# Scores of an autocorrelation block multiplied for 128 mirrored lags, with a second copy of x for the queries

## The chip, the cores and the metric

The kernel runs on one core of a Trainium2 chip. The metric is the device time of one execution in microseconds (us). The kernel before takes 552.41 us, the median of 3 runs (552.38 to 552.47).

## What is computed

```python
x = x + tanh(g_xattn) * autocorrelation(layernorm(x), ctx, ctx)     # 8 heads of 128 columns, L = 256
x = x + tanh(g_ffn) * ffn(layernorm(x))

def autocorrelation(q, k, v):                # per head, along the 256 rows
    corr = ifft(fft(q) * conj(fft(k))).real  # a score for each of 256 lags and each column
    w, idx = top_k(corr, 11)                 # 11 best lags of each column
    w = softmax(w)
    return sum(w[i] * v[min(idx[i] + pos, L - 1)] for i in range(11))

def ffn(x):                                  # W is 1024 x 1024, 16 experts of rank 16
    return x @ W.T + b + sum(probs[e] * (x @ A[e].T) @ B[e].T for e in range(16))
```

x and ctx are 8 x 256 x 1024 in float32.

## The kernel before

The work is cut into 16 units, two for each of the 8 batches: a unit is 512 of the 1024 columns (`HALF`), handled as 4 tiles of 128 (`TILES`), and all 256 rows. Fourier transforms are products with tables of sines and cosines. Rows come in pairs: the two rows of a pair lie in the same partition, so that a sum and a difference (a fold) separate the even and the odd part before a product of half the size.

For a unit u the steps are, with the engine that does each:

- ScalarE takes the first layer norm's sums (`row_sums`, `row_squares`) of the rows of x, GpSimd makes scale and shift (`query_scales`), ScalarE normalizes (`normalize_queries`), GpSimd folds (`fold_queries`).
- TensorE makes the spectra of the queries (`query_spectra`, into the PSUM tile `tq_ps`), and of the values (`even_values` and `odd_values`, into `vo_ps`, each copied away by ScalarE). ctx is folded and split into a rounded and a rest part ahead of it (`fold_values`, `round_values`, `rest_of_values`).
- VectorE multiplies the spectra (`score_products`, `score_sums`), and TensorE turns them back into scores (`scores`): per tile two products of 256 columns, added in PSUM, again in `tq_ps`. ScalarE copies them to `corr` (`copy_scores`, counted by `c_evac`).
- VectorE finds the 11 largest of 256 lags per column (`first_tops`, `top_differences`, `last_tops`), ScalarE takes exponents (`top_exps`, `top_logs`, `all_exps`), VectorE keeps those chosen (`choose`), GpSimd folds them (`fold_weights`).
- TensorE transposes them (`turn_weights`, into `xw_ps`) and transforms them (`even_weights`, `odd_weights`); VectorE multiplies with the values' spectra (`even_products`, `odd_products`, `product_sums`); TensorE transforms back (`outputs`, into `vo_ps`), and VectorE adds the result to x (`add_outputs`) and takes statistics for the second norm (`layer_stats`).

The FFN goes over 16 blocks j of 128 rows: ScalarE normalizes (`normalize_rows`), TensorE transposes (`turn_rows`, into `tq_ps`), the block is split into a rounded part (`round_rows`) and a rest (`rest_of_rows`, VectorE), and TensorE multiplies (`ffn_rounded`, then `ffn_rest`, into `fo_ps`). VectorE adds (`add_ffn`), and SyncE stores.

Before all this the expert weights are multiplied into W in 16 steps over all engines (`prepare_weights(0)` to `(15)`), between the first units' steps. The rooms of A and B are those of `xhat`, `gbias` and the last tile of x: the bias, and the rows of the batch that lies there, are loaded only when TensorE has done all 16 (`after_weights`), and `normalize_rows(0)` first scales that bias (`scale_bias`).

There is no scheduler at run time: each engine has one queue, whose order is written out by hand in its block, with waits on semaphores (L327 to L442 for TensorE, L572 to L755 for ScalarE, L886 to L1086 for VectorE, L1160 to L1251 for GpSimd, L172 to L204 for the loads and stores of SyncE). From unit 3 on the orders repeat as a loop: in one turn k TensorE has the weights and the outputs of unit k, the spectra and scores of unit k + 2, and block k - 3 of the FFN. x lies in a ring of four tiles (`RING`), one per batch, from which both the queries are read and to which the outputs are added.

Of the kernel before, what the change touches and what calls it, by code (L numbers as in the profile page):

```python
# [8 lines left out]
ALU = mybir.AluOpType  # L9
ACT = mybir.ActivationFunctionType  # L10
# [11 lines left out]
RING = 4  # L22
# [6 lines left out]
QC, QS, OC, OS, IDENT = range(0, 5 * P, P)  # L29
# [3 lines left out]
SC, SS = 0, L  # L33
EC, ES, OSIN, OCOS = range(2 * L, 2 * L + 4 * P, P)
INVERSE = 2 * L + 4 * P
# [8 lines left out]
def build(nc, x, ctx_kv, v_last, g_attn, g_ffn, W, bias, A, B, probs, table, value_table, inverse, out):  # L44
    with ExitStack() as ctx:
# [17 lines left out]

        xr = sb("xr", [P, RING, 2, D])
        qh = sb("qh", [P, 2, HALF])
# [38 lines left out]
        pB = xr[:, 3, :, :]  # L104
# [9 lines left out]
        ld_v, ld_vl = ([sem(f"{n}{b}") for b in range(BATCH)] for n in ("ld_v", "ld_vl"))  # L114
# [10 lines left out]
        qp_done, qs_done, c_full, c_evac = (sem(n) for n in ("qp_done", "qs_done", "c_full", "c_evac"))  # L125
        top_step, rel_done, top_summed, bias_done, fold_step = (sem(n) for n in ("top_step", "rel_done", "top_summed",
# [20 lines left out]
        def _(sp):  # L147
# [24 lines left out]
            first_rows(0)  # L172
# [17 lines left out]
            for k in range(0, 8):  # L190
                store(k)
                if k % 2 == 0:
                    load_values((k + 8) // 2)
            store(8)
            store(9)
            store(10)
            store(11)
            store(12)
            store(13)
            store(14)  # L200
# [6 lines left out]
        def _(pe):  # L207
# [52 lines left out]
            def scores(u, read, count):  # L260
# [20 lines left out]
            def even_weights(u, read, count):  # L281
                pe.wait_ge(read, count)
                mm(xw_ps[:, 0, :], tab[:, QC:QC + P], wfold[:, 0, :], start=True, stop=True)  # L283
                mm(xw_ps[:, 1, :], tab[:, QS:QS + P], wfold[:, 1, :], start=True, stop=True).then_inc(we_full, 1)
# [41 lines left out]

            even_values(0)  # L327
            prepare_weights(0)
            odd_values(0, ve_evac, 1)
            query_spectra(0)  # L330
            prepare_weights(1)
            prepare_weights(2)
            scores(0, qp_done, 2)
            prepare_weights(3)
            prepare_weights(4)
            even_values(1, vo_evac, 1)
            query_spectra(1, c_evac, 1)
            odd_values(1, ve_evac, 2)
            prepare_weights(5)
            scores(1, qp_done, 4)  # L340
            prepare_weights(6)
            prepare_weights(7)
            turn_weights(0)
            even_weights(0, wf_done, 1)
            prepare_weights(8)
            prepare_weights(9)
            odd_weights(0, p2e_done, 2)
            even_values(2, vo_evac, 2)
            query_spectra(2, c_evac, 2)
            odd_values(2, ve_evac, 3)  # L350
            prepare_weights(10)
            outputs(0, vo_evac, 3)
            scores(2, qp_done, 6)
            turn_weights(1, p2o_done, 2)
            prepare_weights(11)
            even_weights(1, wf_done, 2)
            prepare_weights(12)
            prepare_weights(13)
            odd_weights(1, p2e_done, 4)
            even_values(3, x1_step, 3)  # L360
            odd_values(3, ve_evac, 4)
            query_spectra(3, c_evac, 3)
            outputs(1, vo_evac, 4)
            scores(3, qp_done, 8)
            turn_weights(2, p2o_done, 4)
            prepare_weights(14)
            prepare_weights(15)
            even_weights(2, wf_done, 3)
            even_values(4, x1_step, 6)
            odd_weights(2, p2e_done, 6)  # L370
            odd_values(4, ve_evac, 5)
            query_spectra(4, c_evac, 4)
            scores(4, qp_done, 10)
            outputs(2, vo_evac, 5)
            turn_weights(3, p2o_done, 6)
            for k in range(3, 11):
# [12 lines left out]
            turn_rows(8, c_evac, 13)  # L389
            even_values(13, x1_step, 33)  # L390
            odd_weights(11, p2e_done, 24)
            query_spectra(13, ft_lo, 9)
            ffn_rounded(8)
            scores(13, qp_done, 28)
            outputs(11, ve_evac, 14)
# [3 lines left out]
            odd_values(13, x1_step, 36)  # L399
            turn_rows(9, c_evac, 14)  # L400
            odd_weights(12, p2e_done, 26)
            ffn_rounded(9)
            even_values(14, vo_evac, 14)
            query_spectra(14, ft_lo, 10)
            outputs(12, ve_evac, 15)
            ffn_rest(9)
            scores(14, qp_done, 30)
# [37 lines left out]
        def _(act):  # L445
# [219 lines left out]
            for k in range(5, 10):  # L665
# [4 lines left out]
                if k % 2 == 0:  # L670
                    row_squares((k + 2) // 2)
# [648 lines left out]
```

## Time and profile before

| | |
|---|---|
| median of the runs | 552.41 us |
| profiled execution | 554.81 us |
| its span, first to last instruction | 553.0 us |
| mean granted TensorE clock | 0.973 |
| TensorE (PE) busy | 498.4 us, 90% |
| VectorE (DVE) busy | 415.9 us, 75% |
| ScalarE (ACT) busy | 238.2 us, 43% |
| GpSimd (POOL) busy | 264.9 us, 48% |
| moved by DMA | 37.71 MB, 68 GB/s in the mean |

Busy time is that of an engine's instructions, overlaps counted once. A row of a timeline has the start, the duration, the engine, the line of the kernel, the operation, its output and inputs and how many instructions it stands for; in brackets is how long the engine was idle before it and who released it. PEld is TensorE's loading of weights. The chain is the work that ended last, followed back from the end.

### The profile page before, as it was taken

What the parts mean: (1) busy time and instruction counts of PE and PEld (TensorE: products, weight loads), DVE (VectorE), ACT (ScalarE), POOL (GpSimd) and SP (SyncE); (2) the same over time, 40 slices, a digit from 0 to 9 for tenths busy, and PEclk for the clock granted to TensorE, in tenths of its full rate; (3) what the DMA queues carried; (4) which work ended last, traced back from release to release, by engine and by line L of the source; (5) the groups of instructions that cost most, each with busy time, mean ns of one, the idle gap of its engine ahead of it and who ended that gap; (6) DMA issues with size and microseconds to landing.
All of it is one profiled execution on the core that took longest, in us unless ns stands there. A gap on an engine that the chain in (4) does not pass through costs nothing.

```text
span 553.0 us, 5687 instructions
## 1 busy us (share of the span) xinstructions
PE 498.4 (90%) x1888; PEld 340.4 (62%) x1888; DVE 415.9 (75%) x771; ACT 238.2 (43%) x349; POOL 264.9 (48%) x237
## 2 busy tenths in 40 slices
PE   0399896897899999999999999999999999979696
PEld 0255462455476767676777776766676767756575
DVE  0149999897989979797979797979796997736410
ACT  3528443653846255634653365535523620410200
POOL 1654927486748373737364645561483810130400
PEclk9999998897999999999999999999999999999699
DMA  7980003033000502040204020312000000000000
GB/s 255 412 329 1 1 0 114 1 114 114 0 1 0 165 27 77 0 183 8 77 0 165 27 76 1 123 68 76 1 38 38 2 19 21 38 39 0 38 39 38
DMA packets 9788, 37.71 MB, mean 68 GB/s; under 512 B 1568, under 2 KB 1568, under 8 KB 8736
## 3 DMA queue, kind: packets, MB, share of 16 engines
q1 hardware_dynamic: 9200, 37.36, 18.3%
q8 instruction: 15, 0.25, 0.2%
q14 instruction: 13, 0.11, 0.1%
q10 hardware_dynamic: 560, 0.00, 0.1%
HBM read 28.97 MB, written 8.39 MB: 68 GB/s over the span
## 4 chain that ended last, share of the span: by engine, by line
PE 79%; DVE 10%; issue 3%; ACT 3%; DMA 2%; POOL 1%; SPq 0%; DVEq 0%; ACTq 0%
PE fo_ps L316 21%; PE fo_ps L323 9%; PE tq_ps L268 5%; PE tq_ps L269 5%; PE vo_ps L295 5%; PE vo_ps L296 5%; PE tq_ps L230 4%; PE fo_ps L219 4%; PE xw_ps L288 3%; PE xw_ps L289 2%; PE xw_ps L278 2%; PE tq_ps L303 2%; DMA prob<-in_value_table 2%; DVE WX L840 2%; PE xw_ps L283 2%
## 5 line engine op out<-in xcount | busy, mean ns | idle before, releaser
L1158 POOL TENSOR_TENSOR prob<-left 128x512 f32<-128x512 f32 x32 | 40.0, 1273 | 114.8 <-DVE left L830 114.8
L316 PE MATMUL fo_ps<-w_hi,xT_r 128*128 128x512 f32 x256 | 87.8, 425 | 2.2 <-ACT xT_r L558 2.2
L316 PE MATMUL fo_ps<-w_lo_r,xT_r 128*128 128x512 f32 x256 | 81.8, 401 | 0.0
L323 PE MATMUL fo_ps<-w_hi,xT_r 128*128 128x512 f32 x256 | 64.6, 404 | 0.0
L316 PEld LDWEIGHTS fo_ps<-w_hi,xT_r 128*128 128x128 f32 x256 | 49.1, 193 | 20.5 <-issue 6.5
L316 PEld LDWEIGHTS fo_ps<-w_lo_r,xT_r 128*128 128x128 f32 x256 | 48.9, 191 | 12.0
L323 PEld LDWEIGHTS fo_ps<-w_hi,xT_r 128*128 128x128 f32 x256 | 47.4, 188 | 12.4 <-issue 1.9
L1147 POOL TENSOR_TENSOR xr<-xr,gbias 128x1024 f32<-128x1024 f32 x16 | 37.8, 2366 | 23.3 <-ACT xhat L551 23.3
L797 DVE MAX8 top<-corr 128x8 f32<-128x256 f32 x64 | 22.5, 413 | 30.9 <-ACT corr L504 30.9
L268 PE MATMUL tq_ps<-inv,QX 128*128 128x256 f32 x128 | 40.3, 398 | 6.0 <-DVE QX L789 5.4
L1118 POOL TENSOR_TENSOR KV<-vt 128x512 f32<-128x512 f32 x16 | 20.4, 1272 | 48.4 <-PE vo_ps L257 36.9
L884 DVE TENSOR_TENSOR xr<-xr,fo_ps 128x1024 f32<-128x1024 f32 x16 | 19.4, 1210 | 31.4 <-PE fo_ps L323 31.4
L504 ACT ACTIVATE corr<-tq_ps 128x1024 f32<-128x1024 f32 x16 | 16.4, 1023 | 59.5 <-PE tq_ps L269 59.5
L269 PE MATMUL tq_ps<-inv,QX 128*128 128x256 f32 x128 | 39.5, 391 | 0.0
L1128 POOL TENSOR_TENSOR KV_r<-KV,KV_r 128x1024 fp32r<-128x1024 f32 x16 | 38.0, 2375 | 2.1 <-ACT KV_r L484 2.1
L520 ACT ACTIVATE prob<-corr,exp_bias 128x256 f32<-128x256 f32 x64 | 27.2, 496 | 25.2 <-DVE exp_bias L824 25.2
L558 ACT ACTIVATE xT_r<-tq_ps 128x1024 fp32r<-128x1024 f32 x16 | 16.4, 1026 | 44.6 <-PE tq_ps L303 44.6
L839 DVE TENSOR_TENSOR WX<-xw_ps,V 128x1024 f32<-128x1024 f32 x16 | 19.5, 1217 | 19.6 <-issue 16.7
L268 PEld LDWEIGHTS tq_ps<-inv,QX 128*128 128x128 f32 x128 | 25.0, 198 | 14.0 <-DVE QX L789 8.2
L295 PE MATMUL vo_ps<-WX,inv 128*128 128x512 f32 x64 | 32.8, 593 | 0.8 <-ACT V L498 0.8
L296 PE MATMUL vo_ps<-WX,inv 128*128 128x512 f32 x64 | 32.7, 592 | 0.0
L527 ACT ACTIVATE WX<-xw_ps,g_t 128x1024 f32<-128x1024 f32 x16 | 17.8, 1115 | 34.4 <-PE xw_ps L278 31.9
(110 smaller groups left out, 1136.7 us busy)
## 6 DMA issues: line engine op xcount, KB each, us to landing
xr<-in_x SPq DMA_DIRECT2D x16, 512.0 KB, 3.9
vt<-in_ctx SPq DMA_DIRECT2D x8, 1024.0 KB, 7.1
out<-xr SPq DMA_DIRECT2D x16, 512.0 KB, 2.6
vl<-in_v_last SPq DMA_DIRECT2D x8, 512.0 KB, 4.6
w_lo<-in_W SPq DMA_DIRECT2D x8, 512.0 KB, 16.1
xr<-in_B SPq DMA_DIRECT2D x1, 1024.0 KB, 12.8
xhat<-in_A SPq DMA_DIRECT2D x1, 512.0 KB, 13.1
gbias<-in_A SPq DMA_DIRECT2D x1, 512.0 KB, 14.2
```

The lines of the kernel that those rows point to most:

```text
L219: last = mm(fo_ps[:, q, :], A_sb[a][:, kd * P:(kd + 1) * P], pB[:, a, q * HALF:(q + 1) * HALF], start=(a == 0), stop=(a == 1))
L268: mm(ps, QX[:, 0, cols], inv[:, SC:SC + L], start=True, stop=False)
L269: last = mm(ps, QX[:, 2, cols], inv[:, SS:SS + L], start=False, stop=True)
L295: mm(vo_ps[:, n, :], inv[:, c0:c0 + P], WX[:, p0, :], start=True, stop=False)
L296: last = mm(vo_ps[:, n, :], inv[:, c1:c1 + P], WX[:, p1, :], start=False, stop=True)
L316: mm(fo_ps[:, q, :], xT_hi[:, k, :], wt[:, k, q * HALF:(q + 1) * HALF], start=(k == 0 and wt is w_hi), stop=False)
L323: last = mm(fo_ps[:, q, :], xT_lo[:, k, :], w_hi[:, k, q * HALF:(q + 1) * HALF], start=False, stop=(k == KD - 1))
L520: nc.scalar.activation(prob[:, t, :], corr[:, t, :], ACT.Exp, bias=exp_bias[:, t:t + 1]).then_inc(exp_done, 1)
L797: nc.vector.max(top[:, t, 0:8], corr[:, t, :]).then_inc(top_step, 1)
L1128: ptt(KV_r[:, 0::2, :], KV[:, 0::2, :], KV_r[:, 1::2, :].bitcast(F32), ALU.subtract).then_inc(kv_lo, 1)
L1147: ptt(x_tile(j // 2, j % 2), x_tile(j // 2, j % 2), gbias[:, :], ALU.add).then_inc(gb_added, 1)
L1158: ptt(prob[:, :, f * P:(f + 1) * P], left[:, :, 0:P], left[:, :, P:L], op).then_inc(fold_step, 1)
```

## The change

The score at lag n - 0.5 and at its mirror image differ only in the sign of the sine part, when the queries are folded about a row that is one further. So the change:

- folds the queries about another row. They get a copy of x of their own in HBM (`xq`, rows paired as `query_rows` says) and one tile for it (`xq_sb`), loaded by `load_queries(b)` when both units of the batch before are normalized. `row_sums`, `row_squares` and `normalize_queries` read that tile.
- lets `x` be loaded later (`add_outputs` now waits for it), with a ring of three tiles in place of four.
- multiplies in `scores` for 128 lags: cosine parts into one half of `tq_ps` and sine parts into the other, 8 products of 128 columns in place of 8 of 256.
- copies the cosine half in `copy_scores`, 512 columns in place of 1024, and adds `unfold_scores` on VectorE: the difference of copy and sine half in PSUM gives the upper 128 lags, the sum the lower. All that waited for `c_evac` now waits for `corr_done`.
- gives the weights' transforms tables of their own (`WC`, `WS`), since the queries' tables differ now.
- writes all five orders anew.

```diff
-RING = 4
+RING = 3
+        xq_sb = sb("xq_sb", [P, 2, D])
-        pB = xr[:, 3, :, :]
+        pB = xr[:, 2, :, :]
...
+            def load_queries(b):
+                if b > 0:
+                    sp.wait_ge(qhat_done, 4 * b)
+                sp.dma_start(xq_sb[:, :, :], xq[b]).then_inc(ld_xq[b], 16)
...
+            first_rows(0)
             first_rows(1)
-            first_rows(2)
+            load_queries(1)
             load_values(1)
+            load_queries(2)
             load_values(2)
-            after_weights(3)
+            load_queries(3)
+            after_weights(2)
             load_values(3)
...
-                for t in range(TILES):
-                    cols = slice(t * P, (t + 1) * P)
-                    ps = tq_ps[:, t // 2, t % 2 * L:(t % 2 + 1) * L]
-                    mm(ps, QX[:, 0, cols], inv[:, SC:SC + L], start=True, stop=False)
-                    last = mm(ps, QX[:, 2, cols], inv[:, SS:SS + L], start=False, stop=True)
+                for n, (c, plane) in enumerate(((SC, 0), (SS, 2))):
+                    for t in range(TILES):
+                        cols = slice(t * P, (t + 1) * P)
+                        last = mm(tq_ps[:, n, cols], QX[:, plane, cols], inv[:, c:c + P], start=True, stop=True)
...
+            def unfold_scores(u):
+                odd = tq_ps[:, 1, :].rearrange("p (t l) -> p t l", t=TILES)
+                dve.wait_ge(c_evac, u + 1)
+                tt(corr[:, :, P:L], corr[:, :, 0:P], odd, ALU.subtract).then_inc(corr_done, 1)
+                dve.wait_ge(corr_done, 2 * u + 1)
+                tt(corr[:, :, 0:P], corr[:, :, 0:P], odd, ALU.add).then_inc(corr_done, 1)
```

TensorE's order around the loop's start and in the loop:

```diff
             scores(4, qp_done, 10)
+            prepare_weights(15)
             outputs(2, vo_evac, 5)
             turn_weights(3, p2o_done, 6)
...
                 even_weights(k, wf_done, k + 1)
-                turn_rows(k - 3, c_evac, k + 2)
+                turn_rows(k - 3, corr_done, 2 * (k + 2))
                 even_values(k + 2, x1_step, 3 * k)
                 odd_weights(k, p2e_done, 2 * (k + 1))
-                odd_values(k + 2, ve_evac, k + 3)
                 query_spectra(k + 2, ft_lo, k - 2)
                 ffn_rounded(k - 3)
+                odd_values(k + 2, ve_evac, k + 3)
                 scores(k + 2, qp_done, 2 * (k + 3))
                 outputs(k, vo_evac, k + 3)
                 turn_weights(k + 1, p2o_done, 2 * (k + 1))
                 ffn_rest(k - 3)
```

VectorE's in the loop (ScalarE now takes `row_squares(3)` and `copy_weights(3)` behind `normalize_rows(0)`):

```diff
                 choose(k)
+                unfold_scores(k + 1)
             for k in range(8, 13):
                 first_tops(k)
+                top_differences(k)
                 add_outputs(k - 2)
-                top_differences(k)
                 even_products(k - 1)
                 add_ffn(k - 5)
                 rest_of_rows(k - 4)
+                top_sums(k)
                 last_tops(k)
-                top_sums(k)
                 layer_stats(k - 2)
+                odd_products(k - 1)
                 score_products(k + 1)
                 exp_biases(k)
                 score_sums(k + 1)
-                odd_products(k - 1)
                 product_sums(k - 1)
```

## Rows read from the trace of the kernel before

**Rows 1.** Busy time, first part of the page.

```profile
PE 498.4 (90%) x1888; PEld 340.4 (62%) x1888; DVE 415.9 (75%) x771; ACT 238.2 (43%) x349; POOL 264.9 (48%) x237
```

**Rows 2.** Windows: start:end, length, busy per engine, clock, DMA share, GB/s.

```profile
80.00:120.00 40.00, 32.63 (x101) 18.12 (x100) 36.17 (x71) 19.75 (x30) 28.05 (x28) 0.91 0.12 44
...
294.57:322.85 28.28, 28.28 (x115) 20.03 (x115) 24.27 (x51) 12.29 (x17) 15.27 (x14) 1.00 0.27 94
...
430.00:460.00 30.00, 29.14 (x118) 20.47 (x117) 29.27 (x55) 12.39 (x17) 13.58 (x10) 1.00 0.05 19
```

**Rows 3.** The chain within one period: start us, us, what.

```profile
218.97 0.43 PE tq_ps L268 x2
...
222.43 0.86 PE vo_ps L295 x2
...
225.86 0.87 PE xw_ps L278 x8
```

**Rows 4.** The chain over the span, the query spectra of two periods.

```profile
181.52 1.72 PE tq_ps L230 x4
...
351.12 1.72 PE tq_ps L230 x4
```

**Rows 5.** Timeline of VectorE in one period.

```profile
223.52 1.41 DVE L797 MAX8 top<-corr 128x8 f32<-128x256 f32 x4 [2.10 <-ACT corr L504]
...
229.22 0.69 DVE L862 TENSOR_TENSOR xr<-xr,vo_ps 128x512 f32<-128x512 f32 x1
229.83 0.68 DVE L863 TENSOR_TENSOR xr<-xr,vo_ps 128x512 f32<-128x512 f32 x1
...
232.26 1.23 DVE L839 TENSOR_TENSOR WX<-xw_ps,V 128x1024 f32<-128x1024 f32 x1 [1.61 <-issue]
...
234.53 1.22 DVE L877 TENSOR_TENSOR xT_r<-tq_ps,xT_r 128x1024 fp32r<-128x1024 f32 x1
```

**Rows 6.** Groups of instructions by line and form: busy us, mean ns, idle before.

```profile
L268 PEld LDWEIGHTS tq_ps<-inv,QX 128*128 128x128 f32 x128 | 25.0, 198 | 14.0 <-DVE QX L789 8.2 <-issue 2.0
...
L504 ACT ACTIVATE corr<-tq_ps 128x1024 f32<-128x1024 f32 x16 | 16.4, 1023 | 59.5 <-PE tq_ps L269 59.5
```

**Rows 7.** Timeline of VectorE, two long operations.

```profile
88.16 4.84 DVE L809 TENSOR_TENSOR top_rel<-top 128x44 f32<-128x44 f32 x1
...
437.24 3.82 DVE L824 SCALAR_TENSOR_TENSOR exp_bias<-log_sum,top 128x4 f32<-128x4 f32 x1
```

**Rows 8.** Timeline of GpSimd at the ends of those.

```profile
91.68 1.25 POOL L1152 TENSOR_TENSOR w_lo_r<-w_lo,w_hi 128x512 fp32r<-128x512 f32 x1
...
438.69 2.35 POOL L1147 TENSOR_TENSOR xr<-xr,gbias 128x1024 f32<-128x1024 f32 x1
```

**Rows 9.** Timeline of TensorE in the ramp.

```profile
117.23 1.02 PE L219 MATMUL fo_ps<-xr,gbias 128*128 128x512 f32 x2
...
131.57 1.22 PE L268 MATMUL tq_ps<-inv,QX 128*128 128x256 f32 x2 [4.01 <-DVE QX L789]
...
143.79 1.12 PE L283 MATMUL xw_ps<-WX,tab 128*128 128x512 f32 x2 [1.21 <-ACT WX L527]
```

**Rows 10.** Timeline of SyncE's queue, the load of the bias.

```profile
119.13 0.43 SPq L170 DMA_DIRECT2D gbias<-in_b  x1
```

**Rows 11.** DMA issues: KB each, median us to landing.

```profile
xr<-in_x SPq DMA_DIRECT2D x16, 512.0 KB, 3.9
...
gbias<-in_b SPq DMA_DIRECT2D x1, 512.0 KB, 5.6
```

**Rows 12.** Timeline of ScalarE in the ramp.

```profile
115.90 1.15 ACT L466 ACTIVATE scrap<-xr,minus_mean 128x1024 bf16<-128x1024 f32 x1
...
139.76 1.14 ACT L537 ACTIVATE gbias<-gbias,g_t 128x1024 f32<-128x1024 f32 x1
140.80 1.23 ACT L551 ACTIVATE xhat<-xr,shift,rstd 128x1024 f32<-128x1024 f32 x1
...
142.62 1.11 ACT L527 ACTIVATE WX<-xw_ps,g_t 128x1024 f32<-128x1024 f32 x1 [0.60 <-PE xw_ps L278]
```

More of the change, by code:

```diff
@@ L358, in _ @@
-            prepare_weights(13)
[L359 to L364, printed above, removed]
+            even_values(3, x1_step, 3)
+            odd_weights(1, p2e_done, 4)
+            query_spectra(3, corr_done, 6)
+            odd_values(3, ve_evac, 4)
+            scores(3, qp_done, 8)
+            outputs(1, vo_evac, 4)
@@ L622, in _ @@
             double_last(2)
[L623 to L624 removed]
+            copy_weights(2)
             round_values(4)
[L626 to L630 removed]
+            normalize_queries(5)
+            top_exps(3)
             constant_term(2)
             copy_even_values(4)
[L633 removed]
             top_logs(3)
+            row_sums(3)
             all_exps(3)
+            copy_odd_values(4)
@@ L636, in _ @@
+            copy_scores(4)
+            prepare_weights(12)
+            normalize_rows(0)
+            row_squares(3)
+            copy_weights(3)
+            round_values(5)
             prepare_weights(13)
-            copy_odd_values(4)
-            round_values(5)
-            copy_scores(4)
             prepare_weights(14)
-            normalize_rows(0)
-            copy_weights(3)
-            normalize_queries(5)
+            normalize_queries(6)
+            top_exps(4)
             round_rows(0)
-            normalize_rows(1)
@@ L646, in _ @@
             constant_term(3)
+            prepare_weights(15)
             copy_even_values(5)
-            double_last(3)
-            prepare_weights(15)
-            top_exps(4)
             top_logs(4)
-            row_sums(3)
             all_exps(4)
             copy_odd_values(5)
+            copy_scores(5)
+            double_last(3)
+            copy_weights(4)
+            normalize_rows(1)
             round_values(6)
-            copy_scores(5)
-            row_squares(3)
-            copy_weights(4)
@@ L659, in _ @@
-            normalize_queries(6)
             round_rows(1)
+            normalize_queries(7)
+            top_exps(5)
             constant_term(4)
             copy_even_values(6)
-            top_exps(5)
             top_logs(5)
-            for k in range(5, 10):
+            row_sums(4)
+            all_exps(5)
+            copy_odd_values(6)
+            copy_scores(6)
+            row_squares(4)
+            normalize_rows(2)
+            copy_weights(5)
+            round_values(7)
+            round_rows(2)
@@ L666, in _ @@
+            normalize_queries(8)
+            top_exps(6)
+            constant_term(5)
+            copy_even_values(7)
+            top_logs(6)
+            for k in range(6, 10):
                 all_exps(k)
+                normalize_rows(k - 3)
                 copy_odd_values(k + 1)
-                round_values(k + 2)
                 copy_scores(k + 1)
                 if k % 2 == 0:
-                    row_squares((k + 2) // 2)
+                    double_last((k + 2) // 2)
+                else:
+                    row_squares((k + 3) // 2)
@@ L684, in _ @@
             all_exps(10)
+            normalize_rows(7)
             copy_odd_values(11)
+            copy_scores(11)
+            normalize_queries(13)
+            double_last(6)
+            copy_weights(10)
             round_values(12)
-            copy_scores(11)
-            row_squares(6)
-            copy_weights(10)
-            normalize_queries(12)
-            normalize_rows(7)
             round_rows(7)
+            top_exps(11)
             constant_term(10)
+            row_sums(7)
@@ L858, in add_outputs @@
                 rows = x_half(u)
+                if u % 2 == 0:
+                    for r in range(2):
+                        dve.wait_ge(ld_x[u // 2][r], 16)
                 dve.wait_ge(o_full, u + 1)
@@ L951, in _ @@
             choose(3)
+            unfold_scores(4)
             first_tops(4)
+            top_differences(4)
+            prepare_weights(14)
             add_outputs(2)
-            top_differences(4)
             even_products(3)
```

524 lines of the change are left out of this document (282 added, 242 removed).

## The prediction, made before the result was known

> **What bounds the kernel now.** I read the busy shares first: TensorE is busy 498.4 us of 553.0, VectorE 415.9, ScalarE and GpSimd under half [rows 1]. The windows then split the span into stages. In the steady loop TensorE is busy in all of each window (28.28 of 28.28 us) at full clock, and VectorE for 24.27. In the ramp it is the other way round: from 80 to 120 us VectorE works 36.2 of 40 us and TensorE 32.6. From 430 to 460 both are full [rows 2]. The chain of waits says the same: the query spectra, the first product on TensorE's path to the scores, recur at 181.52 and 351.12 with four more between that aren't shown, so six periods of 28.27 us [rows 4], and inside one the chain never leaves TensorE. So a microsecond taken from TensorE counts there until VectorE is full; VectorE has two gaps in a period, 2.10 us for the copied scores and 1.61 us for the even weights [rows 5].
>
> **The shorter scores.** A unit has 8 score products of 256 columns, two instructions each, 0.43 us a product: 8 x 0.43 = 3.46 us. An output product of 512 columns takes 0.86, so time follows columns and the weight load is covered; with 128 columns 0.216 a product, 1.73 us a unit, is the end below. It needs a changing weight load every 108 ns. The nearest row is that of the transposes: 8 with 128 columns, each with its own load, take 0.87 us, 108 ns each [rows 3]. The other end is the score loads' own duration, 198 ns in the mean [rows 6]: 16 x 0.198 = 3.17 us. I take 1.75, by the transposes, since they are the same shape on the same engine; the saving is 1.7 us a unit, and 0.3 to 1.73 is kept for the range.
>
> The Trainium skill ("TensorE: Matmul & The Clock Gate", LDWEIGHTS) has a load cost its columns over 1.2, an estimate of 107 ns for 128. By that the load just fits beneath 128 columns, and a unit saves 1.73 us; by the traced duration it would be 0.29. The trace has loads of 198 ns that overlap something, and can't decide between them.
>
> **The unfolding.** VectorE gets two operations of 128x512 a unit with one operand in PSUM. L862 is that shape: 0.69 us alone, and the next starts 0.61 after it [rows 5]. Two cost 1.21 us, 1.25 with the wait of the second for the first. ScalarE's copy halves from 1.02 [rows 6] to about 0.6, and the change makes VectorE's part wait for it; behind it on VectorE stand the top values and everything later.
>
> **The steady period, walked.** TensorE's new loop, with t = 0 at even_weights(k) and the durations of the chain, of which a score, an output and the transposes are shown [rows 3]: 1.72 even weights, 0.87 row transposes, 1.86 even values, 1.77 odd weights, then the query spectra at 6.22, 1.72; 7.46 rounded FFN; 1.40 odd values, moved behind it; 1.75 scores, ending 18.55; 3.44 outputs; 0.87 transposes at 22.0; 3.72 the rest: 26.58 us. VectorE's busy work is 24.2 + 1.25 = 25.5. Starting from the scores' end: copy to 19.2, unfold to 20.5, top values to 24.95, differences to 25.2, add_outputs to 27.6, even products when even_weights(k+1) ends at 28.3, to 30.6; add_ffn, rest_of_rows to 32.9; last tops, sums and statistics to 35.9; odd products 38.2, score products 40.5, bias and sums 42.1, against the next scores at 43.4; product sums 44.4 against the outputs at 45.1; choose 45.5 against scores copied at 45.8. All hold, with 0.3 to 1.3 us to spare. GpSimd's fold after choose (2.5 us) ends 0.4 before turn_weights. One doesn't hold: the query spectra now wait for rest_of_rows directly, since the odd values no longer stand between. Even weights end at 1.72, then 0.09, 2.27 of products, 1.13 add_ffn and 1.13 rest_of_rows [rows 5] give 6.4, against 6.2. So 0.2 stays: T = 26.8, a gain of 1.47 a period.
>
> **GpSimd beside VectorE.** A difference of 44 elements that takes 0.2 us took 4.84 at 88.16, and ended as GpSimd's L1152 ended (92.93); exp_bias took 3.82 at 437.24 [rows 7] with GpSimd at work until 441.0; L1152 and L1147 are the operations it had then [rows 8]. Both read two operands in SBUF. The unfold reads one in SBUF and one in PSUM, like L862, so it shouldn't be hit. But top_differences moves ahead of add_outputs, to 24.95, where GpSimd folds values from 21.5 to 25.8: 0.1 to 0.8 us, that I put inside VectorE's 1.1 us of slack. The later ones stand at 40.5 and after, when GpSimd is idle from 38.
>
> The Trainium skill ("SBUF — State Buffer", Who interferes with whom) has a VectorE instruction with two SBUF inputs contend with GpSimd's reads, and one with a single SBUF input not. The trace agrees in the 4.84 us row. It leaves the unfold free, and holds for the moved differences.
>
> **The ramp.** VectorE bounds it, and gets 1.25 us a unit for units 0 to 4; but the new order drops real stalls: the 4.84 us [rows 7] and the 4.01 us wait before scores(4) at 131.57, after which these ran at half clock (6.5 us) [rows 9]. Walked with the same durations, top values start at 79 for unit 2 (83 before), 104 for unit 3 (115, with an add_outputs and statistics ahead), 130 for unit 4 (139), and prepare_weights(15), moved behind scores(4), ends near 129. That move costs most of it back. The FFN bias may be loaded only after the last preparation; before, that was at 118.1 [rows 9], its load was issued at 119.13 [rows 10] and wasn't wanted by ScalarE until 139.76 [rows 12]. The two row loads of that step are issued ahead of it and a third, of the queries, is passed on the same queue, long ready by then. Now: 129 + 1.0 issue + 5.6 landing [rows 11] = 135.6. ScalarE stands in scale_bias, with normalize_rows(0), row_squares(3) and copy_weights(3) queued behind: 1.14 + 1.23 + 2.6 + 1.11 [rows 12] brings even_weights(3) to 141.7, and TensorE idles 8 us. Before it was 143.79 [rows 9]: 2.1 gained. The first iteration of the loop, 30.1 us before (143.79 to 181.52 [rows 4, 9], less the 7.6 by which even_weights stand ahead of the spectra), walks at 27.7: 4.5 us at even_weights(4). Ends: 0 and 10 us.
>
> **The queries' own copy.** 8 MB more are read. The one tile is reloaded after normalize_queries(2b - 1); in the loop that is at 5.0, landed by about 10.5 (512 KB of x take 3.9 [rows 11], 1 MB some 5.5 by that), and row sums end at 12.7, when exp is due at 14.3. The x ring of three is then needed only by add_outputs, a batch later. SP's stores behind the wait are 0.2 us from it. Nothing, while those hold; 1 to 2 us once where they don't.
>
> **The tail.** From even_weights(11): three scores shorter, 5.2 us, and VectorE two unfolds longer, 2.5 us, in a stretch where it was busy 29.3 of 30 [rows 2], but with the 3.82 us of exp_bias in it [rows 7]. Between scores(14) and (15) I count 23.4 us for TensorE and 23.6 for VectorE. outputs(14) moves to cover the copy after the last transposes, 1 us. I take 4 us, 0 to 7.
>
> **Sum.** 4.5 + 7 x 1.47 + 4.0 = 18.8 us. The profiled execution took 554.8 with its span of 553.0; the median of the runs is 552.4, 0.4% less, and the sum is laid on that: 552.4 - 18.8 = 533.6 us.
>
> **Rivals.**
> (a) The weight load isn't covered at 128 columns. For it: loads of 198 ns against 108 to fit in. Against it: the transposes. At 155 to 198 ns an instruction the period is 27.4 to 28.0; 7 x 0.3 to 0.9, the ramp's 4, the tail's 1 to 2: 540 to 546 us.
> (b) Slower: VectorE's two-SBUF operations meet GpSimd in every period. VectorE is full at 1.2 us of such waits a period, and at 2.8 us the whole gain is gone. For: two rows of 4 us; against: none in the steady loop before, and my walk has under 1. At 4.6 us T is 30.1: 7 x 1.8 + tail and ramp gains lost = about 562 us.
> (c) The one-time stall of ScalarE for the bias, or the wait for queries, is longer, and the ramp gives nothing or loses 2 us: 538 to 541 us.
> (d) Better: no stall at the query spectra, bias covered, tail at 7: 7 x 1.7 + 10 + 7 = 29 us, 524.
>
> **Chances.** Forecast 0.60 (its own range 527 to 541), (a) 0.14, (b) 0.10, (c) 0.09, (d) 0.07. The range leaves out most of (b) and the edge of (d): 525 to 546 us. A measurement of this kernel can tell 0.2% (1.1 us) from no change: faster 0.87, within it 0.03, slower 0.10.
>
> **What would show it.** Score products at 0.216 us each in the chain (0.38 would be (a)); periods of 26.8 with VectorE near 25.6 and a TensorE wait of 0.2 before the query spectra, released by L877's operation; a wait of ScalarE on the bias of 5 us or more, and TensorE idle before even_weights(3); unfolds of 0.6 to 0.7 us whatever GpSimd does. It is wrong if periods are above 27.9, if top_differences is long in each unit, or if the chain leaves TensorE for VectorE in the loop.

## The result, and the profile after

The median is 544.81 us (542.72 to 545.79) against 552.39 us before: a ratio of 0.9858, with an interval of 0.9829 to 0.9887. The change saves 7.6 us where 18.8 were forecast. The time lies inside the range of the prediction (525 to 546), inside that of rival (a) (540 to 546) and 4 us above that of rival (c) (538 to 541). The profiled execution took 545.8 us with a span of 544.0. It is 1.0 us above the median of its kernel, and the profiled one of the kernel before is 2.4 us above its own (554.8), so places in the two traces are compared to a microsecond or two.

The profile page of the changed kernel, its busy line (answers to [rows 1]):

```profile
PE 474.7 (87%) x1888; PEld 321.9 (59%) x1888; DVE 427.0 (78%) x803; ACT 231.9 (43%) x349; POOL 268.8 (49%) x237
```

TensorE is busy for 23.7 us less and VectorE for 11.1 us more. The span fell by 9.0. So TensorE stands idle for 14.7 us that it did not before, and the question is where.

Groups of instructions by form, changed kernel (busy us, mean ns of one, idle before; answers to [rows 6]):

```profile
L283 PE MATMUL tq_ps<-inv,QX 128*128 128x128 f32 x256 | 36.6, 304 | 14.4 <-DVE QX L850 14.4
L283 PEld LDWEIGHTS tq_ps<-inv,QX 128*128 128x128 f32 x256 | 35.5, 217 | 18.2 <-DVE QX L850 16.9 <-issue 0.5
L855 DVE TENSOR_TENSOR corr<-corr,tq_ps 128x512 f32<-128x512 f32 x16 | 11.0, 687 | 17.1 <-ACT corr L551 17.1
L857 DVE TENSOR_TENSOR corr<-corr,tq_ps 128x512 f32<-128x512 f32 x16 | 11.0, 687 | 0.6
L551 ACT ACTIVATE corr<-tq_ps 128x512 f32<-128x512 f32 x16 | 9.6, 597 | 18.7 <-PE tq_ps L283 18.7
```

The two unfolds take 687 ns each in the mean of 16, as forecast, and the copy 597. TensorE now waits 14.4 us in all for the products that the scores read (QX), where it waited 5.4 us before. All of it lies in the ramp, the first 150 us: 2.12, 4.25, 4.96 and 3.05 us ahead of the scores of units 1 to 4.

Windows of the changed kernel (start:end, length, busy of PE, PEld, DVE, ACT, POOL, clock, DMA share, GB/s; answer to [rows 2]):

```profile
80.00:120.00 40.00, 30.69 (x94) 16.54 (x92) 35.88 (x75) 17.45 (x27) 21.97 (x20) 0.91 0.11 40
120.00:150.30 30.30, 17.98 (x58) 11.14 (x58) 23.19 (x46) 13.71 (x24) 16.17 (x18) 0.84 0.40 138
320.93:348.11 27.18, 26.81 (x114) 18.70 (x115) 25.23 (x49) 13.35 (x22) 14.07 (x10) 1.00 0.23 78
430.00:460.00 30.00, 30.00 (x137) 22.88 (x136) 25.07 (x51) 7.34 (x12) 6.10 (x7) 1.00 0.14 53
```

The period of the loop is 27.18 us (28.28 before). The hole is in the second row: from 120 to 150.3 TensorE works 18.0 us of 30.3, at a granted clock of 0.84, and VectorE is idle for 7 us too. So for a good part of it the two wait for something else.

Timelines of the changed kernel in that hole (start us, us, engine line op, idle before and its releaser; TensorE, SyncE and ScalarE; answers to [rows 9], [rows 10] and [rows 12]):

```profile
131.09 3.78 PE L283 MATMUL tq_ps<-inv,QX 128*128 128x128 f32 x16 [3.05 <-DVE QX L850]
134.66 1.91 PE L234 MATMUL fo_ps<-xr,xhat 128*128 128x512 f32 x2
136.37 1.48 PE L234 MATMUL fo_ps<-xr,gbias 128*128 128x512 f32 x2
...
138.72 0.43 SPq L176 DMA_DIRECT2D gbias<-in_b  x1
...
144.59 1.15 ACT L584 ACTIVATE gbias<-gbias,g_t 128x1024 f32<-128x1024 f32 x1 [8.57 <-DMA gbias<-in_b]
...
150.33 2.07 PE L297 MATMUL xw_ps<-WX,tab 128*128 128x512 f32 x2 [8.18 <-ACT WX L574]
```

TensorE waits 3.05 us for the score products, does the scores in 3.78 us (1.95 in the loop) and then prepare_weights(15) (L234), the last reader of the space into which the FFN bias is loaded. Up to the scores the new order is no later than the old one, whose scores(4) started at 131.57 [rows 9], though there prepare_weights(15) was already done by then. Here it ends near 137.7, the bias is issued at 138.72, and ScalarE has then waited 8.57 us for it. With three steps queued behind it on ScalarE, even_weights(3) starts at 150.33, where it stood at 143.79 before [rows 9].

The chain of waits of the changed kernel, one turn of the loop (start us, us, what; answers to [rows 3] and [rows 4]):

```profile
320.93 1.96 PE tq_ps L245 x4
...
331.71 1.78 PE tq_ps L283 x16
...
336.93 0.88 PE xw_ps L292 x8
...
344.49 1.22 DVE WX L908
345.70 1.13 DVE xr L955
346.83 1.15 DVE xT_r L948
...
348.11 0.67 PE tq_ps L245
```

The scores take 1.78 us, 111 ns an instruction. Ahead of the query spectra at 348.11 the chain leaves TensorE for VectorE: weight products, add_ffn (L955), rest_of_rows (L948).

To see the gain by place, I cut each profiled span at even_weights(4) and at the query spectra of unit 13 (each from TensorE's timeline):

| kernel | start to even_weights(4) | to query spectra(13) | to the end | span |
|---|---|---|---|---|
| before | 173.5 | 204.9 | 174.6 | 553.0 |
| forecast, as differences | -4.5 | -10.3 | -4.0 | |
| changed | 178.9 (+5.4) | 196.4 (-8.5) | 168.7 (-5.9) | 544.0 |

The first piece gave 9.9 us less than forecast, and the second 1.8 less. The last piece seems to have given 1.9 more, but 2.6 us of its 5.9 belong to the two executions and not to the kernels. Both have the same wait of 2.50 us ahead of the odd weights of the last unit (TensorE's timeline, kernel before, then changed kernel):

```profile
496.41 2.08 PE L288 MATMUL xw_ps<-WX,tab 128*128 128x512 f32 x2 [2.50 <-DVE WX L840]
...
489.58 1.13 PE L302 MATMUL xw_ps<-WX,tab 128*128 128x512 f32 x2 [2.50 <-DVE WX L908]
```

After it TensorE ran at about half rate in the first and at full rate in the second, and the way to the row transposes that follow (517.95 and 509.60) took 21.5 us in one (granted clock 0.89) and 20.0 in the other (1.00). The FFN block behind them took 1.0 us more in the first too (from 521.03 to 537.08 and from 512.69 to 527.70). The traces of the experiments have both lengths of both stretches, whatever the edit: 20.0 or 21.5 to 21.7 us, and 14.8 to 15.3 or 16.0 to 16.3. Without the two stretches the last piece fell from 137.1 to 133.6 us, by 3.4.

### The profile page after: what moved, and what is told of

Its sections match the earlier page's. It is cut to its first block, busy times and chain, and to the rows that moved or that the text cites. A ratio compares the mean times of both kernels' runs of the same rounds, so it can differ in the third digit from the quotient of the medians.

```text
span 544.0 us, 5727 instructions
## 1 busy us (share of the span) xinstructions
PE 474.7 (87%) x1888; PEld 321.9 (59%) x1888; DVE 427.0 (78%) x803; ACT 231.9 (43%) x349; POOL 268.8 (49%) x237
## 4 chain that ended last, share of the span: by engine, by line
PE 68%; DVE 11%; POOL 7%; issue 6%; DMA 4%; ACT 3%; SPq 1%; DVEq 0%; POOLq 0%; ACTq 0%
PE fo_ps L330 21%; PE fo_ps L337 9%; PE tq_ps L283 5%; PE vo_ps L309 5%; PE vo_ps L310 5%; PE tq_ps L245 4%; PE fo_ps L234 3%; DMA gbias<-in_A 3%; PE xw_ps L297 3%; PE xw_ps L292 2%; PE xw_ps L298 2%; DVE WX L908 2%; PE xw_ps L302 2%; DVE xr L955 1%; PE xw_ps L303 1%
## 5 line engine op out<-in xcount | busy, mean ns | idle before, releaser
L567 ACT ACTIVATE prob<-corr,exp_bias 128x256 f32<-128x256 f32 x64 | 27.3, 498 | 54.5 <-DVE exp_bias L892 54.5
L283 PE MATMUL tq_ps<-inv,QX 128*128 128x128 f32 x256 | 36.6, 304 | 14.4 <-DVE QX L850 14.4
L1192 POOL TENSOR_TENSOR eq<-qh 128x512 f32<-128x512 f32 x16 | 20.7, 1291 | 54.2 <-PE tq_ps L245 54.2
L283 PEld LDWEIGHTS tq_ps<-inv,QX 128*128 128x128 f32 x256 | 35.5, 217 | 18.2 <-DVE QX L850 16.9
L955 DVE TENSOR_TENSOR xr<-xr,fo_ps 128x1024 f32<-128x1024 f32 x16 | 19.4, 1210 | 27.6 <-PE fo_ps L337 27.6
L234 PE MATMUL fo_ps<-xr,xhat 128*128 128x512 f32 x32 | 18.3, 655 | 19.7 <-DMA gbias<-in_A 19.7
L309 PE MATMUL vo_ps<-WX,inv 128*128 128x512 f32 x64 | 33.8, 610 | 0.4 <-DVE WX L923 0.4
L310 PE MATMUL vo_ps<-WX,inv 128*128 128x512 f32 x64 | 33.2, 600 | 0.0
L598 ACT ACTIVATE xhat<-xr,shift,rstd 128x1024 f32<-128x1024 f32 x16 | 19.7, 1234 | 24.1 <-POOL shift L1223 24.1
```

What stands on the lines that cost most here:

```text
L234: last = mm(fo_ps[:, q, :], A_sb[a][:, kd * P:(kd + 1) * P], pB[:, a, q * HALF:(q + 1) * HALF], start=(a == 0), stop=(a == 1))
L283: last = mm(tq_ps[:, n, cols], QX[:, plane, cols], inv[:, c:c + P], start=True, stop=True)
L309: mm(vo_ps[:, n, :], inv[:, c0:c0 + P], WX[:, p0, :], start=True, stop=False)
L310: last = mm(vo_ps[:, n, :], inv[:, c1:c1 + P], WX[:, p1, :], start=False, stop=True)
L567: nc.scalar.activation(prob[:, t, :], corr[:, t, :], ACT.Exp, bias=exp_bias[:, t:t + 1]).then_inc(exp_done, 1)
L955: tt(rows, rows, fo_ps[:, :, :].rearrange("p q n -> p (q n)"), ALU.add).then_inc(f_evac, 1)
```

## Experiments

All ratios below are against the kernel before, measured beside it. The pieces come from one trace of each kernel. The scores of "wide" kernels are those of before: 256 lags, no unfolding.

**1. The new orders with the old scores.** The changed kernel, with its orders and its queries' copy, but wide scores.

```diff
-                for n, (c, plane) in enumerate(((SC, 0), (SS, 2))):
-                    for t in range(TILES):
-                        last = mm(tq_ps[:, n, cols], QX[:, plane, cols], inv[:, c:c + P], start=True, stop=True)
+                for t in range(TILES):
+                    mm(ps, QX[:, 0, cols], inv[:, SC:SC + L], start=True, stop=False)
+                    last = mm(ps, QX[:, 2, cols], inv[:, SS:SS + L], start=False, stop=True)
...
-                tt(corr[:, :, P:L], corr[:, :, 0:P], odd, ALU.subtract).then_inc(corr_done, 1)
-                tt(corr[:, :, 0:P], corr[:, :, 0:P], odd, ALU.add).then_inc(corr_done, 1)
```

> The change with its scores made wide again: 8 products of 256 columns from tables that hold both mirrored halves, a copy of 1024 columns, no unfold; the new orders, the queries' own copy and the ring of three stay. Theory A (TensorE's path sets the loop): each period grows by the 1.7 us of the scores, to about 28.9, less 0.1 for what VectorE is spared, and the scores at half clock in the ramp grow from 3.7 to 7 us: about 565 us (558 to 572). Rival B (VectorE's unfold is what ate the gain): VectorE gets 1.25 us a unit back and the time stays at 545 or falls to about 540.

Measured: 572.16 us, ratio 1.0349 (1.0309 to 1.0388). Rival B falls. Theory A has the direction, but its range ends at 572 and its centre is 7 us too low. The narrowing is worth 27.3 us in these orders (its rows give 16 x 1.66 = 26.6), and what came with it, the orders, the queries' own copy and the ring of three together, costs 20 us. In the profiled span even_weights(4) start at 186.9, 13.4 later than before, and the scores of units 1 to 4 take 5.4 to 6.1 us where the loop's take 3.6. The loop loses 3.2 us against the kernel before.

**2. The narrow scores in the old orders.** The kernel before, with only the narrow scores and the unfolding.

```diff
-SC, SS = 0, L
+SC, SS, EC, ES, OSIN, OCOS, INVERSE = range(0, 7 * P, P)
...
+                tt(corr[:, :, P:L], corr[:, :, 0:P], odd, ALU.subtract).then_inc(corr_done, 1)
+                tt(corr[:, :, 0:P], corr[:, :, 0:P], odd, ALU.add).then_inc(corr_done, 1)
+                dve.wait_ge(corr_done, 2 * (u + 1))
```

> The kernel before with only the scores narrowed: 128 lags, half copy, unfold in front of the first top values, waits on the unfold; old orders, ring of four, queries from x as before. The queries are still folded about the old row, so the scores of this kernel belong to other lags; its time is that of the same instructions. Theory A: the loop's period is 28.27 - 1.7 = 26.6 with no wait before the query spectra, the bias is loaded early as before, and the whole is about 537 us (532 to 541), below the change. Rival C (the new orders are needed, the old ones have VectorE late for the narrow scores): 545 us or more.

Measured: 545.24 us, ratio 0.9855 (0.9823 to 0.9888), the same as the changed kernel, and not the 537 of theory A: rival C. The pieces differ: 170.3, 197.5 and 175.6 us. The old order is 8.6 us better in the ramp, 1.1 worse in the loop and 6.9 worse in the tail (5.0 without the two stretches). The new orders are thus worth 6 to 8 us behind the ramp and lose as much in it. This kernel also lacks the queries' own copy and the ring of three, so the runs don't part these from the orders. Three rows of its timelines show what the orders cure (VectorE, then GpSimd; then TensorE in the tail):

```profile
252.43 2.00 DVE L812 TENSOR_TENSOR top_rel<-top 128x44 f32<-128x44 f32 x1
...
252.00 2.37 POOL L1150 TENSOR_TENSOR xr<-xr,gbias 128x1024 f32<-128x1024 f32 x1 [1.36 <-ACT xhat L549]
...
442.18 1.94 PE L301 MATMUL tq_ps<-tab,xhat 128*128 128x128 f32 x8 [3.88 <-DVE corr L795]
```

The difference of 44 elements, 0.20 us elsewhere (334.44), takes 2.00 while GpSimd adds the bias to x1, and the weight products behind it are late; the chain passes through this operation in every second turn (27.7 us, the others 26.7). In the tail TensorE waits 3.88 us for the unfolded scores themselves. The Trainium skill ("SBUF — State Buffer", Who interferes with whom) has a VectorE instruction with two SBUF inputs contend with a GpSimd instruction that reads SBUF. This trace agrees, with the row of 2.00 us.

**3. No unfolding.** The changed kernel, with both halves copied by ScalarE and the sums and differences left out.

```diff
-                tt(corr[:, :, P:L], corr[:, :, 0:P], odd, ALU.subtract).then_inc(corr_done, 1)
-                tt(corr[:, :, 0:P], corr[:, :, 0:P], odd, ALU.add).then_inc(corr_done, 1)
```

> The change without the unfold: ScalarE copies both halves (1024 columns) and VectorE takes the top values of them; the difference and sum of the halves are left out, so the scores are not the reference's. Theory A: the loop stays at 27.1 to 27.2 us, since the wait ahead of the query spectra starts at the even weights and not at the unfold; the ramp, where VectorE is on the path, gives 1.25 us for each of 4 to 5 units: 538 to 540 us. Rival B (VectorE bounds the loop too): the periods also fall to 26.6 or less, 534 us or below.

Measured: 545.38 us, ratio 0.9855 (0.9817 to 0.9894). Theory A is right on the loop (196.6 us for the middle piece, 196.4 with the unfolding) and wrong on the ramp, and rival B is wrong. VectorE has two operations of 0.69 us a unit less, and the kernel is no faster, in the ramp either, though VectorE is busy 36 of 40 us there. The edit isn't pure: ScalarE's copy takes 1.02 us in place of 0.60. VectorE's timeline in the ramp, changed kernel first, then the one without the unfolding:

```profile
79.97 0.69 DVE L855 TENSOR_TENSOR corr<-corr,tq_ps 128x512 f32<-128x512 f32 x1 [1.45 <-ACT corr L551]
...
86.88 1.22 DVE L931 TENSOR_TENSOR xr<-xr,vo_ps 128x1024 f32<-128x1024 f32 x1 [0.91 <-PE vo_ps L310]
...
120.20 0.20 DVE L888 TENSOR_REDUCE top_sum<-top_exp 128x4 f32<-128x44 f32 x1 [1.94 <-ACT top_exp L556]
```

```profile
80.03 1.41 DVE L862 MAX8 top<-corr 128x8 f32<-128x256 f32 x4 [1.80 <-ACT corr L551]
...
86.44 1.22 DVE L928 TENSOR_TENSOR xr<-xr,vo_ps 128x1024 f32<-128x1024 f32 x1 [1.85 <-PE vo_ps L310]
...
119.61 0.20 DVE L885 TENSOR_REDUCE top_sum<-top_exp 128x4 f32<-128x44 f32 x1 [2.75 <-ACT top_exp L557]
```

The first wait grew from 1.45 to 1.80 us, by the longer copy. The other two grew from 0.91 to 1.85 and from 1.94 to 2.75, and took up what was left of the saving. VectorE waits in turn for the outputs that TensorE does behind the scores and for ScalarE's exponents, and TensorE for VectorE's products. In this stretch no engine is full, and shortening VectorE's work moved its waits.

**4. The wait of each period.** The changed kernel with rest_of_rows ahead of add_ffn on VectorE.

```diff
-                add_ffn(k - 5)
                 rest_of_rows(k - 4)
+                add_ffn(k - 5)
```

> The change with one swap on VectorE: rest_of_rows(j + 1) ahead of add_ffn(j), in the loop and in the three unrolled turns where it stood behind. Theory A (in the loop the query spectra wait for rest_of_rows): seven to eight periods fall from 27.2 to about 26.6, no TensorE wait ahead of the query spectra: 4 us less than the change, 541 us. Rival B (VectorE is full): the sum of its work is the same, so no change beyond 1 us.

Measured: 541.85 us, ratio 0.9798 (0.9748 to 0.9848): theory A's time, but the intervals of the two kernels overlap (the four runs are two near 539.8 and two near 543.9). The trace is clearer: between even_weights(4) and the query spectra of unit 13 lie 194.1 us (178.8 to 372.9) against 196.4, and the wait ahead of the query spectra is gone. So 2.3 us of the gain are shown there, and the rest isn't.

**5. The last weight tile ahead of scores(4).** One step moved on TensorE.

```diff
+            prepare_weights(15)
             scores(4, qp_done, 10)
-            prepare_weights(15)
```

> The changed kernel (544.8 us) with one step moved on TensorE: the transposes of the last weight tile, prepare_weights(15), stand ahead of scores(4) and no longer behind it. In the changed kernel scores(4) waited from 128.04 to 131.09 for QX and ran at half clock (3.78 us), so the last weight tile was done at 137.7, the bias (which loads into the space of A) was issued at 138.72, landed 5.8 us later, and even_weights(3) started at 150.33 after 8.2 us of idle TensorE. Theory A (the landing of the bias sets the end of the ramp): the last weight tile is done by about 131, the bias lands by about 138, even_weights(3) starts at 143 to 144, and all that follows is 6 to 7 us earlier: 538 us (536 to 540). Rival B (the wait only changes its name, because VectorE's queue behind unit 4's scores is as late as the bias): even_weights(3) stays at 149 to 150 with VectorE or ScalarE named as its releaser, and the time is 544 to 546.

Measured: 539.82 us, ratio 0.9778 (0.9757 to 0.9799). This is theory A's range (536 to 540), with a gain of 5.0 us where it said 6 to 7. In the traces even_weights(4) start at 171.3 instead of 178.9, 7.6 earlier. This trace has the long form of both stretches of the tail (2.8 us), the changed kernel's the short. Timelines of this kernel (TensorE, SyncE, ScalarE):

```profile
127.84 1.02 PE L234 MATMUL fo_ps<-xr,xhat 128*128 128x512 f32 x2
...
131.03 2.05 PE L283 MATMUL tq_ps<-inv,QX 128*128 128x128 f32 x16 [1.32 <-DVE QX L850]
...
130.59 0.43 SPq L176 DMA_DIRECT2D gbias<-in_b  x1
...
136.33 1.15 ACT L584 ACTIVATE gbias<-gbias,g_t 128x1024 f32<-128x1024 f32 x1 [2.09 <-DMA gbias<-in_b]
...
142.07 2.07 PE L297 MATMUL xw_ps<-WX,tab 128*128 128x512 f32 x2 [3.95 <-ACT WX L574]
```

The scores start at the same time (131.03 against 131.09), since QX comes no earlier. But the idle time ahead of them is filled, they run at full rate (2.05 us against 3.78), and the bias is issued 8.1 us earlier. ScalarE's wait falls from 8.57 to 2.09.

**6. The bias behind the copied weights.** ScalarE does row_squares(3) and copy_weights(3) before normalize_rows(0).

```diff
-            normalize_rows(0)
             row_squares(3)
             copy_weights(3)
+            normalize_rows(0)
```

> The changed kernel with one step moved on ScalarE: normalize_rows(0), the first step that needs the bias, stands behind row_squares(3) and copy_weights(3). TensorE's even_weights(3) then no longer stands behind the bias's landing, but turn_rows(0), the next step on TensorE, still does. Theory A: even_weights(3) starts at about 143 and fills 3.8 of the 8.2 us of wait; turn_rows(0) waits for the bias until about 147: 541 us (539 to 543). Rival B (only the first user changes, and turn_rows(0) takes the whole wait because ScalarE does row_squares(3), 2.4 us, and copy_weights(3), 1.1 us, before the bias in time that was idle anyway): 544 to 546. If the bias's landing is not the cause at all, nothing moves: 545.

Measured: 542.14 us, ratio 0.9814 (0.9790 to 0.9838). Its interval overlaps the changed kernel's. In the trace even_weights(3) start at 142.1 instead of 150.3 (0.7 of it is an earlier start of everything, as scores(0) show, 35.04 against 35.72). Then turn_rows(0) wait 1.85 us for the bias and the even values 2.29 us for GpSimd, and even_weights(4) start at 174.9 instead of 178.9. That is theory A's case, with the size that it gave.

**7. Two more weight tiles into the gap ahead of scores(3).** As 5, with prepare_weights(13) and (14) ahead of scores(3).

```diff
+            prepare_weights(13)
+            prepare_weights(14)
             scores(3, qp_done, 8)
             outputs(1, vo_evac, 4)
-            prepare_weights(13)
-            prepare_weights(14)
```

> As the run with prepare_weights(15) ahead of scores(4), and also prepare_weights(13) and (14) ahead of scores(3) on TensorE, where TensorE had waited 4.96 us for QX (103.75) and the scores then ran at half clock. Theory A (the ramp's loss is TensorE waiting for QX with work queued behind that was ready): the wait ahead of scores(3) falls from 5.0 to under 2 us and the weights are done about 3 us earlier again; with the bias no longer last the time is 536 us (533 to 539). Rival B (VectorE's queue sets the ramp and TensorE's order doesn't matter beyond the bias): the same as the run with only prepare_weights(15) moved, within 1 us. Rival C: VectorE's split of the weights (w_lo), which then stands ahead of unit 3's scores, makes TensorE wait in its place, and it is slower than that run.

Measured: 539.45 us, ratio 0.9775 (0.9755 to 0.9794): rival B. The wait for QX ahead of scores(3) fell from 4.96 to 1.51 us, as theory A said, and TensorE then waited 3.46 us (1.40 before the move) for the folded values (KV_r, from GpSimd). Beyond the bias, the place of these two weight tiles makes no difference that the runs can tell.

**8. The three edits together,** 4, 6 and 7.

> The three edits together: prepare_weights(13) to (15) moved into the gaps on TensorE, normalize_rows(0) behind copy_weights(3) on ScalarE, rest_of_rows ahead of add_ffn on VectorE. If the ramp and the 0.4 us wait of each period are separate losses, their gains add: 536 from the first, 3 less from the third (which gave 541.85 alone against 544.8), and 0 to 2 less from the second: 532 us (529 to 536), which is my forecast for the change itself. If one hides the other, it is 536 to 541.

Measured: 535.14 us, ratio 0.9693 (0.9676 to 0.9711), inside the range for gains that add (529 to 536) and 3 us above its centre. Once more:

> The kernel with all three edits once more, in five rounds beside the one above: 535.1 (534 to 536), faster than the changed kernel (544.8) and than the kernel before (552.5).

Measured: 534.64 us, ratio 0.9673 (0.9646 to 0.9700), as expected.

**9. The same without the move of tiles 13 and 14,** so 4, 5 and 6.

> The kernel with all three edits without the move of prepare_weights(13) and (14): that move alone added nothing to the move of prepare_weights(15) (539.45 against 539.82 us). If it is idle here too, the time is that of the kernel with all three, 535; if it had been hidden behind the wait for even_weights(3) that the other edits now shorten, this is 1 to 3 us slower, 536 to 538.

Measured: 533.92 us, ratio 0.9651 (0.9625 to 0.9677). The move of 13 and 14 gives nothing here either (the kernels with it took 534.64 and 535.14). This is the best version: 10.9 us below the changed kernel and 18.5 below the one before. The single edits gave 5.0, 2.7 and 3.0 us, 10.7 together, though the last two of these are hardly clear of the scatter of their runs. Timelines of this kernel (ScalarE, then TensorE):

```profile
137.93 1.11 ACT L574 ACTIVATE WX<-xw_ps,g_t 128x1024 f32<-128x1024 f32 x1 [1.52 <-PE xw_ps L292]
138.94 1.14 ACT L584 ACTIVATE gbias<-gbias,g_t 128x1024 f32<-128x1024 f32 x1
...
139.10 1.12 PE L297 MATMUL xw_ps<-WX,tab 128*128 128x512 f32 x2 [1.21 <-ACT WX L574]
```

ScalarE no longer waits for the bias, and even_weights(3) no longer stand behind it.

**10. Wide scores in the mended orders.** Kernel 8 with the scores and the edit of experiment 1.

> The kernel with all three edits (535.1 us), but with the scores as before the change: 256 lags, products of 128 by 256, no unfolding. It gives the worth of the narrow scores once the ramp's order is mended. The wide scores take 3.61 us against 1.95 in the rows, 1.66 more for each of 16 units, 26.6 in all where nothing hides them; in the changed kernel the same exchange cost 27.3 us (572.16 against 544.81). Theory A (TensorE carries the period and the narrowing counts in full at every unit): 558 to 562. Rival B (the narrowing only counts where VectorE's own queue is not the later one; in the first 150 us VectorE hides it): 16 units less the five of the ramp, 11 by 1.66 or 18 us: 553.

Measured: 558.23 us, ratio 1.0084 (1.0052 to 1.0116). Theory A, at the low end of its range: against 534.6 to 535.1 with narrow scores the narrowing counts for some 23 us of the 26.6 that the rows give. It counts in the ramp too, by 7 us (176.7 against 169.6 and 169.8 in the two traces of kernel 8), and in the middle piece by 10.5. The pieces of the span:

| kernel | to even_weights(4) | to query spectra(13) | to the end | median |
|---|---|---|---|---|
| wide, orders of before | 173.5 | 204.9 | 174.6 | 552.4 |
| narrow, orders of before (2) | 170.3 | 197.5 | 175.6 | 545.2 |
| wide, changed orders (1) | 186.9 | 208.1 | 174.7 | 572.2 |
| narrow, changed orders | 178.9 | 196.4 | 168.7 | 544.8 |
| wide, mended orders (10) | 176.7 | 204.6 | 174.5 | 558.2 |
| narrow, mended orders (9) | 168.7 | 194.2 | 169.1 | 533.9 |

(The last row is without the move of tiles 13 and 14. Up to 2.8 us of a difference in the fourth column can be the two stretches of the tail.) Narrowing alone gave 7.2 us, the rest of the change alone loses 20, both together save 7.6. Here the parts have no price apart.

## Why the prediction was right or wrong

**The shorter scores: right.** 1.78 us a unit in the loop, where 1.75 was taken. The loads overlap fully although the trace gives each 217 ns, and rival (a) is out. The transposes were the right row and the loads' own duration the wrong one. By the rule of the Trainium skill ("TensorE: Matmul & The Clock Gate", LDWEIGHTS) a load is an estimate of 107 ns; the 111 ns of an instruction agree with it.

**The unfolding: right.** 0.69 us for each operation, and never long beside GpSimd. That leaving it out would give nothing back, even where VectorE is the busier engine, was not foreseen (experiment 3).

**The steady period: right in mechanism, the wait under-sized.** I had the query spectra wait 0.2 us for rest_of_rows. They waited 0.4 and ran 1.95 us instead of 1.72 after it, so the period was 27.2 and not 26.8, and the piece gave 8.5 instead of 10.3 us. One sign of being wrong came true with it: the chain leaves TensorE for VectorE in the loop, as the walk's own 0.2 us already had it. With that wait gone the turns average 26.8 (experiment 4; 282.3 to 336.0 in experiment 9's kernel is two turns of 26.85).

**GpSimd beside VectorE: right in the loop, not in the ramp.** top_differences takes 0.20 us in its new place in every turn of the loop but one (0.53 us), against 2.00 us in its old one beside narrow scores (experiment 2). Rival (b), slower by such waits, did not happen, and experiment 2 shows that without this move part of it would have. (Its price is summed wrongly: 552.4 and 7 x 1.8 are 565 us, not 562.) The ramp's paragraph says that the new order drops the stall of 4.84 us [rows 7]. It only shrank, and another came (VectorE's timeline, changed kernel):

```profile
62.65 3.28 DVE L892 SCALAR_TENSOR_TENSOR exp_bias<-log_sum,top 128x4 f32<-128x4 f32 x1
...
89.34 2.04 DVE L877 TENSOR_TENSOR top_rel<-top 128x44 f32<-128x44 f32 x1
```

In most turns the two take 0.15 and 0.20 us, so some 5 us of VectorE's time in the ramp went into them.

**The ramp: wrong, and this is the step that failed.** "prepare_weights(15), moved behind scores(4), ends near 129": it ended near 137.7. The rest of that sum held (1.0 to the issue, 5.8 to the landing, the three steps on ScalarE), so even_weights(3) came at 150.3 and not at 141.7. The wait for the bias was foreseen; its start was taken from a walk of VectorE without waits or slow restarts, and the ends of 0 and 10 us for the ramp left out a loss. Three things made it late. VectorE was later than its walk: it began the top values of units 2, 3 and 4 at 81.4, 109.6 and 137.0, where the walk has 79, 104 and 130, and the score products were ready at 131.0 where the walk needs them by about 126; the scores then took 3.78 us and the tile some 3.0 instead of 1.7, since TensorE had been idle 3.05 us ahead of them and ran at about half rate; and the tile stood behind both. Experiment 5 takes out the second and third and moves the issue from 138.72 to 130.59, with QX as late as before. The first piece was forecast at 4.5 us gained and lost 5.4: 8.6 us of that miss stand at even_weights(3), and 0.9 in the turn behind them, which took 28.6 us where 27.7 were walked. With the orders mended it gives 4.8, though by another order than I had walked. Why QX was 5 us late I can only read: top_rel took 2.04 us at 89.34 beside GpSimd's KV_r, exp_bias 3.28 at 62.65 (it ended as GpSimd's operation on w_lo_r did), and the waits of experiment 3; no run separates them.

**The queries' own copy: right, as far as it was tried.** No wait of TensorE in the loop is released by it, and the mended kernel, which has it, reaches the forecast time. In the ramp ScalarE waited 2.50 us for its load (row sums at 74.37). Whether that cost anything, and what the copy costs alone, wasn't tried.

**The tail: right.** 3.4 us where 4 were taken, without the two stretches that differ between executions of one and the same order; with them it reads 5.9. It comes from the order and the narrowing together: narrow scores alone give nothing there (experiment 2), and wide scores in the mended order give nothing either (experiment 10).

**The sum and the rivals.** Rival (c), a longer one-time wait for the bias that makes the ramp lose 2 us, was the right mechanism. Its price (538 to 541) was too small, since it let the ramp lose 2 us at most and it lost 5.4. The forecast of 533.6 us is what the kernel takes with three steps in another place (533.92); that the two meet so closely is partly luck, as the ramp's gain then comes from an order that was never walked.

## What to carry to other kernels

When a step is moved behind another on one engine, write down everything that may start only after it, and give its end a bound from a whole late case, with the waiting and the slow restart that follow: here one step of 1.7 us carried a load and an 8 us wait, and its move alone gave back 5.0 of the 11.2 us that were missing. In a ramp, an engine that is 90% busy is not thereby the bound; look for the waits that two engines hand each other, and put work that is ready into them. Reordering and shortening are to be measured together and apart, since their effects don't add.

## What the runs showed that I had not expected

After 1.2 to 1.5 us of idle time TensorE's next block ran at its full rate (scores in 2.05 us, experiments 5 and 7). After 3.05 to 8.2 us it ran at about half in the changed kernel (scores 3.78 us, even weights 3.77 instead of 1.98). After the 2.50 us in the tail it did the one in the kernel before (2.08 us) and the other in the changed kernel (1.13 us), and no edit of the order explains that. Filling half a wait gave back more than the whole wait of 3.05 us: 1.73 us saved in idle time and 1.73 in the scores (experiment 5). The mean granted clock from 120 us to the end of the ramp is 0.84 in the changed kernel, between the levels of 1.2 and 2.4 GHz; in kernel 9 the same stretch has 1.00:

```profile
120.00:148.40 28.40, 22.26 (x83) 12.93 (x84) 28.01 (x52) 20.11 (x31) 22.24 (x24) 1.00 0.41 148
```

VectorE, which was idle for 7.1 us of 30.3 there, is idle for 0.4 of 28.4 in it. So this end of the ramp now looks like VectorE's; no run takes work from it here to show that.
